# A four-stage transformer kernel: another order in the opening of its Mamba stage, in its chunk loop and in its experts' norm

### What is the reference?

```python
x = hidden_states                                     # 2 x 1024 x 256
# layer 0: Mamba mixer, gated MLP, MLP with table-lookup weights
z, xb, B, C, dt = split(rmsnorm(x, ln1_w) @ in_proj_w)  # 512, 128, 128, 512, 8 columns
xb, B, C = split(silu(causal_conv(concat(xb, B, C), taps=4)))
dt = softplus(dt + dt_bias);  A = -exp(A_log)
y = ssd_chunked(x_h * dt, dt * A, B, C)               # chunks of 128 tokens: masked decay
y = y + D * x_h                                       # products, and a state from chunk to chunk
x = x + rmsnorm(y * silu(z), norm_w) @ out_proj_w
x = x + (silu(rmsnorm(x) @ gate_w) * (rmsnorm(x) @ up_w)) @ down_w
x = x + lut_mlp(layernorm(x))
# layer 1: attention with 16 heads of 128, then 8 experts of which each token takes 2
x = x + attention(layernorm(x))
h = layernorm(x)
top2, weight = softmax(top_k(h @ router_weight.T + router_bias, 2))
out = x + sum(weight[e] * expert_e(h) for e in top2)
```

### What was edited?

Three parts.

1. **Opening of the Mamba stage.** The products of dt, its transposes and its sums are now issued between the first blocks of group 0. TensorE makes dt's columns of groups 0 and 1, then turns the last group of the norm, then block 0, dt of groups 2 and 3, dt's transposes, blocks 1 and 2, dt's sums, block 3, the decay rows, block 4, the mask, and blocks 6, 5 and 7. Blocks 8 and 9 (`held`) come behind the scores and decay rows of chunk 0. ScalarE and VectorE follow the same order; the scaling of the output weights and their rounding stand behind the first block's taps and the copies of dt.
2. **Chunk loop.** Gates left over from `late_of(n-1)` come ahead of `mix(n)` in all chunks.
3. **Experts' norm.** The statistics of the second batch's first group are issued in the attention's last section, the scaling of both groups is done by GpSimd (`apply_rows_gpsimd`, with mean and root as two columns), and each later step of the second batch comes one block earlier. `y` has four buffers, with three semaphores as before; a store waits for the one three back, and GpSimd issues a store ahead of the weights' subtraction.

```diff
+    def apply_rows_gpsimd(pool, i):
+        pool.drain()
+        pool.wait_ge(turned, KD * (first + min(i, GROUPS)))
+        m, r = moments[:, slot(i), :, :], root[:, slot(i), :]
+        for t in range(TG):
+            last = pool.tensor_scalar(rows_of(i, t), source[:, tile(i, t), :], m[:, t, 0:1], r[:, t:t + 1], ALU.subtract, ALU.mult)
+        last.then_inc(normed, 1)
...
-    opening = [(0, m) for m in range(IP)]
+    opening = [(0, m) for m in (0, 1, 2, 3, 4, 6, 5, 7)]
+    held = [(0, m) for m in (8, 9)]
...
+        dt_products(pe, 0)
+        dt_products(pe, 1)
+        turn_last(pe)
+        project((0, 0))
+        dt_products(pe, 2)
+        dt_products(pe, 3)
+        turn_dt(pe)
+        project((0, 1))
+        project((0, 2))
+        sum_steps(pe)
+        project((0, 3))
+        pe.wait_ge(done["sums_copied"], 1)
+        pe.wait_ge(done["cum_done"], 1)
+        pe.wait_ge(done["masks"], 4)
         decay_rows(0)
-        for block in opening:
-            project(block)
-            if block[1] == 0:
-                add_mask(0)
+        project((0, 4))
+        add_mask(0)
+        project((0, 6))
+        project((0, 5))
+        project((0, 7))
+        pe.wait_ge(*dma["out_split"])
         for n in range(TILES + 1):
             if n < TILES:
                 turn_and_scores(n)
             if n + 1 < TILES:
                 decay_rows(n + 1)
+            if n == 0:
+                for block in held:
+                    project(block)
...
(ScalarE)
+        copy_dt_rows(act, 0)
+        copy_dt_rows(act, 1)
+        take_conv((0, 0))
+        exp_rate(act)
+        copy_dt_rows(act, 2)
+        copy_dt_rows(act, 3)
+        scale_out(act)
+        exp_dt(act)
+        take_conv((0, 1))
+        take_conv((0, 2))
+        log_steps(act)
+        conv_tanh((0, 0))
+        split_sums(act)
+        conv_tanh((0, 1))
+        take_conv((0, 3))
         exp_rows(0)
...
(VectorE)
+        prep_weights(dve)
         dve.memset(state[:, :, :], 0.0).then_inc(done["state_done"], 1)
+        conv_taps((0, 0))
+        prep_out(dve)
+        prep_steps(dve)
+        conv_taps((0, 1))
+        prep_sums(dve)
+        conv_end((0, 0))
+        conv_taps((0, 2))
+        conv_end((0, 1))
+        conv_taps((0, 3))
+        conv_end((0, 2))
+        conv_taps((0, 4))
+        gate((0, 6))
+        conv_end((0, 3))
+        conv_taps((0, 5))
+        gate((0, 7))
+        conv_end((0, 4))
+        conv_end((0, 5))
...
-            if opens:
-                for block in gates(late_of(n - 1)):
-                    gate(block)
+            for block in gates(late_of(n - 1)):
+                gate(block)
             dve.drain()
             if n < TILES:
                 mix(n)
+            if n == 0:
+                for block in held:
+                    gate(block)
...
             if n:
                 take_variance(n - 1)
-            if not opens:
-                for block in gates(late_of(n - 1)):
-                    gate(block)
...
+    MOE_AT["last"][22].append(("moe_norm", 0))
...
-    XR, XS, YR, OR = 10, 4, 3, 4
+    XR, XS, YR, YS, OR = 10, 4, 4, 3, 4
...
-    LATE = {0: [("stats", 0)], 1: [("apply", 0), ("stats", 1)], 2: [("turn", 0), ("apply", 1)], 3: [("turn", 1)], 4: [("turn", 2)],
-            5: [("turn", 3), ("rows", 0)], 6: [("rows", 1)], 7: [("logits", 0), ("first", 0)], 8: [("second", 0)],
-            9: [("ranks", 0), ("blocks", 0)], 10: [("place", 0)], 11: [("weigh", 0), ("scatter", 0)],
-            12: [("experts", 0), ("scatter", 1)], **{11 + m: [("scatter", m)] for m in range(2, 8)}}
+    LATE = {0: [("apply", 0), ("stats", 1)], 1: [("apply", 1), ("turn", 0)], 2: [("turn", 1)], 3: [("turn", 2)],
+            4: [("turn", 3), ("rows", 0)], 5: [("rows", 1)], 6: [("logits", 0), ("first", 0)], 7: [("second", 0)],
+            8: [("ranks", 0), ("blocks", 0)], 9: [("place", 0)], 10: [("weigh", 0), ("scatter", 0)],
+            11: [("experts", 0), ("scatter", 1)], **{10 + m: [("scatter", m)] for m in range(2, 8)}}
...
+            if n >= YS:
+                pool.wait_ge(*stored(n - YS))
...
+            elif step == "apply":
+                if m == 0:
+                    pool.wait_ge(*attention["done"])
+                norm["apply_rows_gpsimd"](pool, GROUPS + HALF + m)
...
         for n in range(N):
+            if n >= 3:
+                store(n - 3)
             if FIRST <= n + FIRST_AHEAD < EXPERTS:
                 weights.low(pool, n + FIRST_AHEAD)
-            if n >= 3:
-                store(n - 3)
```

More of the change, by code:

```diff
@@ L774, in gate_at @@
         return block[0] * Z_BLOCKS + block[1] - XBC_BLOCKS
-    opening = [(0, m) for m in range(IP)]
-    ring = [*opening, *(user for n in range(TILES + 1) for user in early_of(n) + ([("out", n - 1)] if n else []) + late_of(n))]
+    opening = [(0, m) for m in (0, 1, 2, 3, 4, 6, 5, 7)]
+    held = [(0, m) for m in (8, 9)]
+    ring = [*opening, *held, *(user for n in range(TILES + 1) for user in early_of(n) + ([("out", n - 1)] if n else []) + late_of(n))]
     projects = [user for user in ring if user[0] != "out"]
@@ L1104, in feed @@
             act.activation(ff["down"][0][:, rows, :], ff["down_raw"][:, rows, :], ACT.Copy).then_inc(ff["down_hi"], 1)
[L1106 to L1115 removed]
+        act.wait_ge(done["prep"], 1)
+        copy_dt_rows(act, 0)
[13 more added lines that the diff above has]
+        take_conv((0, 3))
+        exp_rows(0)
+        conv_tanh((0, 2))
+        take_conv((0, 4))
+        gate_tanh((0, 6))
+        exp_decay(0)
+        conv_tanh((0, 3))
+        take_conv((0, 5))
+        conv_tanh((0, 4))
+        gate_tanh((0, 7))
+        conv_tanh((0, 5))
         for n in range(TILES + 1):
@@ L1920, in handle @@
                 routing.open_vector(dve, e["m"])
+            elif what == "moe_norm":
+                norm["stats"](dve, GROUPS + HALF + e["m"])
             elif what == "invert":
@@ L2398, in load_back @@
             if p == 0:
-                for n in range((b + 1) * J - YR, (b + 1) * J):
+                for n in range((b + 1) * J - YS, (b + 1) * J):
                     sp.wait_ge(*stored(n))
@@ L2637, in late @@
                 norm["stats"](dve, group)
-            elif step == "apply":
-                norm["apply"](dve, group)
             elif step == "turn":
```

98 lines of the change are left out of this document (41 added, 57 removed).

### What did one profiled run look like?

How to read it: one execution, slowest core, us unless ns; L and a number is a source line. 1 busy time by engine, 2 the same in 40 slices (tenths; PEclk the granted TensorE clock), 3 DMA queues, 4 the chain that set the end, 5 groups by cost and what they waited for, 6 DMA issues and landing times.

```text
span 1772.6 us, 30979 instructions
## 1 busy us (share of the span) xinstructions
PE 1580.7 (89%) x9482; PEld 1333.7 (75%) x9482; DVE 1212.2 (68%) x2679; ACT 981.2 (55%) x2094; POOL 625.0 (35%) x658
## 2 busy tenths in 40 slices
PE   3498998888999899999999988999999997988895
PEld 2366666777888788888888877788888886866784
DVE  6677654888856667666766674766666666768685
ACT  2465553555433566666666654656665665555453
POOL 5234355444334323322322222322223222545632
PEclk9799998999999999999999998999999999999998
DMA  4000011000100600000000000010000000232344
GB/s 114 1 1 1 1 48 60 19 12 7 22 1 1 162 25 25 24 0 24 24 24 0 6 19 25 1 36 14 24 24 13 11 24 7 80 119 71 116 137 137
DMA packets 78388, 64.60 MB, mean 36 GB/s; under 512 B 16656, under 2 KB 72704, under 8 KB 78288
## 3 DMA queue, kind: packets, MB, share of 16 engines
q1 hardware_dynamic: 74544, 53.08, 10.6%
q0 software_dynamic: 3744, 10.26, 1.6%
HBM read 44.89 MB, written 18.43 MB: 36 GB/s over the span
## 4 chain that ended last, share of the span: by engine, by line
PE 64%; DVE 18%; issue 6%; ACT 5%; DVEq 3%; POOL 3%; DMA 1%; POOLq 0%; ACTq 0%; SPq 0%
PE psum L54 10%; PE psum L55 9%; PE psum L56 9%; PE psum L1774 6%; PE psum L1787 4%; PE psum L1790 4%; PE psum L1788 4%; PE psum L1764 3%; PE psum L1766 3%; PE psum L1765 3%; DVE table_leaves L590 2%; DVE mamba_conv_sum L1156 2%; DVE attn_probs L1895 1%; DVE gated_hidden L463 1%; DVEq L459 1%
## 5 line engine op out<-in xcount | busy, mean ns | idle before, releaser
L1972 POOL TENSOR_SCALAR attn_probs<-attn_probs,attn_inverse 128x128 f32<-128x128 f32 (+7 forms) x256 | 191.6, 749 | 516.0 <-DVE attn_inverse L1923 515.8
L1845 ACT ACTIVATE attn_probs<-attn_probs,attn_neg_max 128x128 f32<-128x128 f32 (+7 forms) x256 | 198.5, 775 | 146.5 <-DVE attn_neg_max L1895 145.2
L1840 ACT ACTIVATE attn_pt_hi<-psum 128x512 fp32r<-128x512 f32 (+3 forms) x384 | 184.7, 482 | 162.4 <-PE psum L1774 162.2
L1891 DVE TENSOR_TENSOR attn_pt_lo<-psum,attn_pt_hi 128x512 fp32r<-128x512 f32 (+3 forms) x384 | 212.0, 553 | 43.5 <-ACT attn_pt_hi L1840 40.8
L1774 PE MATMUL psum<-ident,attn_probs 128*128 128x128 f32 x1152 | 191.9, 276 | 22.5 <-DVE x_tok L1931 11.8
L1895 DVE CUSTOM_DVE_ANT_0 attn_probs<-psum,attn_mask 128x128 f32<-128x128 f32 (+7 forms) x256 | 192.8, 754 | 13.6 <-PE psum L1766 4.7
L1787 PE MATMUL psum<-attn_pt_hi,attn_v_hi 128*128 128x512 f32 (+3 forms) x384 | 160.9, 419 | 22.3 <-DVE attn_pt_lo L1891 11.9
L1774 PEld LDWEIGHTS psum<-ident,attn_probs 128*128 128x128 f32 x1152 | 141.6, 141 | 48.1 <-DVE attn_pt_lo L1891 13.4
L1764 PE MATMUL psum<-attn_k_hi,attn_q_hi 128*128 128x512 f32 (+3 forms) x384 | 132.0, 344 | 3.7 <-DVE attn_neg_max L1895 3.5
L1790 PE MATMUL psum<-attn_pt_hi,attn_v_lo 128*128 128x512 f32 (+3 forms) x384 | 134.7, 351 | 0.0
L1788 PE MATMUL psum<-attn_pt_lo,attn_v_hi 128*128 128x512 f32 (+3 forms) x384 | 134.2, 349 | 0.0
(11 more groups left out here) (383 smaller groups left out, 4704.9 us busy)
## 6 DMA issues: line engine op xcount, KB each, us to landing
moe_xrow<-moe_slots_x SPq DMA_DIRECT2D x46, 129.0 KB, 2.1
moe_slots_x<-attn_z_raw SPq DMA_DIRECT2D x4, 1032.0 KB, 12.3
attn_qkv_raw<-in_L_attn_W_Q_dram SPq DMA_DIRECT2D x32, 128.0 KB, 2.2
attn_qkv_raw<-in_L_attn_W_K_dram SPq DMA_DIRECT2D x32, 128.0 KB, 2.6
attn_qkv_raw<-in_L_attn_W_V_dram SPq DMA_DIRECT2D x32, 128.0 KB, 2.6
attn_wo_raw<-in_L_attn_W_O_dram SPq DMA_DIRECT2D x16, 256.0 KB, 3.2
moe_weights_raw<-_L_ffn_gate_up_proj_dram SPq DMA_DIRECT2D x8, 512.0 KB, 4.8
x_in<-_attn_hidden_states_dram SPq DMA_DIRECT2D x4, 512.0 KB, 5.7
```

Source lines behind the costliest of these rows:

```text
L1845: act.activation(probs_view(e), probs_view(e), ACT.Exp, bias=stat(neg_max, e), scale=-1.0, accum_out=stat(sums, e)).then_inc(exp_done, 1)
L1891: dve.tensor_tensor(lo, work_view(e), hi.bitcast(F32), ALU.subtract).then_inc(work_done, 1)
L1972: pool.tensor_scalar(probs_view(e), probs_view(e), stat(inverse, e), 1.0, ALU.mult, ALU.mult).then_inc(probs_ready, 1)
```

### How long did it take before?

| what | value |
|---|---|
| median of 3 runs | 1780.62 us (1779.36 to 1780.88) |
| the profiled execution | 1774.34 us |
| its span | 1772.6 us |
| mean granted TensorE clock | 0.968 |
| TensorE busy | 1580.7 us (89%) |
| TensorE weight loads | 1333.7 us (75%) |
| VectorE busy | 1212.2 us (68%) |
| ScalarE busy | 981.2 us (55%) |
| GpSimd busy | 625.0 us (35%) |
| chain that ended last | TensorE 64%, VectorE 18%, issue 6%, ScalarE 5%, VectorE's sequencer 3%, GpSimd 3%, DMA 1% |

### Did it help?

Faster: a run takes 1.2% less time than it did.

| what | before | after |
|---|---|---|
| median | 1780.53 us (1779.36 to 1780.88, 4 runs) | 1758.36 us (1757.65 to 1759.70, 4 runs) |
| ratio of the runs | | 0.9877, 95% interval 0.986 to 0.9895 |
| profiled execution, its span | 1774.34, 1772.6 us | 1757.65, 1755.9 us |
| mean granted TensorE clock | 0.968 | 0.969 |
| TensorE, VectorE, GpSimd busy | 1580.7, 1212.2, 625.0 us | 1579.5, 1210.3, 636.5 us |

The change makes the kernel 22 us faster (19 to 25 by the interval); forecast were 20 (1760.6 us, range 1752 to 1774). The busy times of TensorE and VectorE fell by 1.2 and 1.9 us only: what went is mostly waiting. The two profiled executions differ by 16.7 us, less than the medians, since that of before was 6 us under its median and that of after 0.7.

A forecast was written before the change was run, and what follows sets the result against it. TensorE was taken to hold 64% of the chain of waits, VectorE 18%. Opening 5.3, gates 7.5 and experts 7.2 us sum to 20.0 us, bringing the median from 1780.62 to 1760.6 us, range 1752 to 1774.

The forecast's parts named there:

- the steps behind the running sums: Opening: VectorE's remaining taps, gates and ends after the sums at 63.9 us, put at 17.5 us, ending the convolutions at 81.4.
- the 0.2 on z: Attention's last section: the moved statistics' last small step can meet GpSimd's weight split and delay z by 0.2 us.
- Rival A: Opening: brings nothing, since dt's chain meets GpSimd twice, each up to 4.5 us; 1765.9 us, chance 0.2.
- rival D: Chunks 0 to 3: TensorE stays at its lower clock after the opening, making the kernel slower, 1793 us; chance 0.04.
- 6 x 1.3 = 7.8, of which I take -7.5: Chunk loop: TensorE's wait for a gate ahead of the output product, 1.3 us, goes in six chunks; -7.5 us taken.
- the lower bound of -10: Chunk loop: the gates gain up to 10 us, as chunk 6 ran at clock 0.90 and smaller gaps may keep the clock.
- Rival B: Chunk loop: the gates bring nothing, as the mixed product or ScalarE's decay is as late; 1768.1 us, chance 0.12.
- I take 2.7, the nearest row: Experts: GpSimd's scaling takes 2.7 us a group, four at the gated stage's 0.67 us; bounds 1.38 and 5.4.
- the bound of -2: Experts: only 2 us gained if the scaling holds the blocks and TensorE's in-order transposes wait; forecast was -7.2.
- Rival C: Experts: scatters don't move, as GpSimd's scaling is slow; only the statistics' 2.1 us remain; 1765.7 us, chance 0.1.
- are not what comes later: Experts, ahead of the scattered rows: a fourth y buffer lets ScalarE run one store ahead, so the blocks don't bound.
- the 0 taken for them: Experts: the second group's statistics beside GpSimd's scaling are not held up, 0 us taken out of 0 to 1.9.

The follow-up runs named there:

- e1: The kernel before with the opening's part of the change alone: ratio 0.9975 (0.9959 to 0.999) to the kernel before, -4.5 us.
- e3: The kernel before with the experts' norm part of the change alone: ratio 0.9966 (0.9953 to 0.9979) to the kernel before, -6.0 us.
- f2: The changed kernel with GpSimd's cast and subtraction of the gate weights moved from the opening behind chunks 3, 7 and 11: ratio 0.9848 to before, median 1752.35 us.
- e2: The kernel before with the chunk loop's gates part of the change alone: ratio 0.9942 (0.9926 to 0.9957) to the kernel before, -10.3 us.
- e4: The kernel before, unchanged, profiled once more: the profiled execution took 1776.75 us.
- f1: The changed kernel, unchanged, run again as the measure of its group: ratio 0.9868 (0.9845 to 0.989) to before, median 1755.39 us.
- g1: The changed kernel with three y buffers instead of four: ratio 0.9877 (0.986 to 0.9894) to before, median 1757.88 us.
- g3: f2 with the output weights' scaling and rounding taken off dt's chain and GpSimd's subtraction behind dt's last step: ratio 0.9844 to before, median 1752.45 us.
- f3: The changed kernel with the experts' scaling back on VectorE, all else as changed: ratio 0.9865 (0.9842 to 0.9888) to before, median 1753.92 us.
- g4: g3 with the experts' scaling back on VectorE as in f3: ratio 0.9816 (0.9801 to 0.9831) to before, median 1747.96 us.
- g2: The changed kernel with GpSimd's scaling by one column and a constant, mean not subtracted, one run only: 563 ns an instruction against 1248.

### Why was the prediction right, step by step?

**The whole.** 20 us forecast, 22 measured, and the sum of the parts alone 20.8. All three terms were off: the opening by 0.8 and the experts by 1.2 us too much, the gates by 2.8 too little (by the times of e1 to e3). That the sum comes out this close is luck in part. The forecast also kept the 6.3 us between the profiled execution and the median of before; after they were 0.7 apart, so the 1754.3 us written for a profiled execution became 1757.65. Two of its sums are slightly off: the steps behind the running sums add up to 17.8 us, not 17.5 (81.7 for 81.4), and 7.5 less the 0.2 on z is 7.3. Neither changes a reading.

**Opening: right, by its mechanism.** The forecast had one of dt's steps meet GpSimd's 4.49 us subtraction and end with it: VectorE's L854 did, and f2 shows the cause by taking GpSimd's work away. L851's 0.96 us beside the cast weren't in the forecast; the steps behind the long meeting took 1.3 us instead of 1.9. dt's end, the last convolution and the gain (5.3 forecast, 4.5 by e1, whose interval is 1.8 to 7.3) followed. Rival A, nothing won, is out. What was missed is small: from the last convolution to the mask product it took 9.9 us where before took 8.6 (86.6 to 95.23). The transposes at 81.11 begin behind a wait at the lower clock, and the projections from 84.86 are still at 0.43 us each, where before the same products had been through that by 90.4 us. It is rival D's mechanism in small; by 90 us the clock was back, and chunks 1 and 6 have 1.00. The Trainium skill, page "TensorE: Matmul & The Clock Gate", section "HAM oscillation — how this bites in real kernels", says that bursts parted by waits begin slow each time; the trace agrees, with 0.43 us a product from 61.75 us behind a wait of 11.89, from 75.37 behind 3.63, and from 84.86 in the burst that began behind 2.81; the products from 66.85 and 88.67 are at 0.23 again.

**Gates: right in kind, the term mis-sized.** "6 x 1.3 = 7.8, of which I take -7.5" set all six waits at that of the row read, 1.30 us. Chunks 5 and 6 had 2.08 us each, so the six were 9.4 us. The rest is the clock: chunk 6 of before ran at 0.90 and has 1.00 in e2 and after. From one start of the skip products to the next, chunks 6 and 10 gained 2.9 and 2.0 us where their waits were 2.1 and 1.3. The measured 10.3 us (7.7 to 13.2) lie just beyond the lower bound of -10, which had named this. Rival B is out.

**Experts: the step that failed is the scaling's duration.** "I take 2.7, the nearest row" for a group on GpSimd; it is 5.09 and 4.83 us. The upper bound, 5.4, would have been right. The mechanism written beside the bound of -2, that the scaling holds the blocks and TensorE's in-order transposes wait for it, is what the trace shows: 3.52 us at 1578.03. From the first transposes (blocks 0 and 1, back to back) to those of block 45, the last, the traces have:

| kernels | us |
|---|---|
| before, e4, e1, e2 | 169.5, 171.0, 169.8, 169.7 |
| part 3 as changed: e3, after, f1, f2, g1, g3 | 165.7, 166.2, 165.9, 165.3, 165.8, 165.5 |
| scaling on VectorE: f3, g4 | 163.3, 163.2 |
| scaling with one column: g2 | 162.3 |

So part 3 is worth 4.3 us in this stretch (the means, 170.0 less 165.7), 6.0 by e3's time with an interval of 3.7 to 8.4, and g2 comes to 7.7, which is near the 7.2 that were forecast with a fast scaling; its rows are routed otherwise, so it only supports this. The slow scaling shows ahead of block 3: VectorE begins it 1.9 us sooner against the stage's start, where the forecast had 4.8. From there on its chain held: the tags came 5.0 us sooner, 3.1 more than block 3 where 2.7 were forecast, the last scatter 5.6, and GpSimd's DMAs at 1.27 us each set the time of block 23. That the blocks "are not what comes later" was true, and cost something: TensorE got there earlier, waited 2.85 us instead of 1.08, and began block 23 at the lower clock: 4.4 to 4.5 us to the next block in the kernels of the second line but g1, 2.9 in the first and third but e4. The statistics beside GpSimd's scaling took 1.41 us as ever, so the 0 taken for them was right. The Trainium skill, page "SBUF — State Buffer", section "Who interferes with whom", gives 0 for such a pair, and the trace agrees (1.41 us at 1574.04, beside the scaling that began at 1572.89). Rival C's end, 2.1 us, is excluded by e3's interval, though the slow scaling that it is built on came.

**What stays open.** Why g4 is 4.5 us under g3 while f3 is 1.5 under f1: the traces give 2.3 and 2.6 us for the stage, and the rest may be the runs' spread. Of part 3, the share of the earlier statistics and that of the steps one block sooner were not tried apart.

### What carries over to other kernels?

A long instruction of GpSimd beside a chain of short ones on VectorE can cost the chain up to its own length (4.43 us for 0.29 in the changed kernel). Look in the trace for a short instruction that ends with a long one, and move the long one to a stretch that doesn't bound the kernel (f2, g3). When work is moved to another engine, take the duration of the very form (1248 ns, not 674), or the upper bound; and try whether moving the step in time alone does it (f3). A gap of TensorE costs its length, and in some places products at half the clock behind it: 1.5 us more behind six of the waits ahead of block 23, nothing behind others as long.

### What was not expected of the hardware?

- GpSimd's 128x256 `tensor_scalar` takes 563 ns as two products with one per-partition column and a constant, and 1248 ns as a subtraction and a product with two columns. VectorE takes 1.38 us for four of the latter.
- During that scaling VectorE's operations with all operands in SBUF nearly kept their time (L2732 0.42 us at 1577.29, within the scaling from 1572.89 to 1577.98; L2736 once 0.62 for 0.43, at 1573.33), while beside GpSimd's two-input subtractions they wait for its end (L2732 again, 1.04 to 2.03 us between 1588 and 1602, and the 4.43 us of L854). Its one-input cast held L851 too (0.96 us), but not the reciprocal ahead of it, which takes one input (0.94 us at 51.22, 0.95 in before without the cast), and the subtraction at 1586 didn't hold an operation with an input in PSUM (L2703, 0.69 us at 1586.95, as at 1579.89). So the prediction's "an operation of VectorE with all operands in SBUF waits until GpSimd's instruction ends" is too wide: the kinds of both instructions count. Which property of them decides isn't shown.
- Ahead of block 23 TensorE waits for rows. Behind waits of 1.08 (before), 1.97 (e2), 2.08 (f3), 2.11 (e1) and 2.15 us (g4) it took 2.9 us to the next block; behind 2.21 (g3), 2.22 (f2), 2.34 (g2), 2.61 (f1), 2.76 (e3) and 2.85 us (after) 4.4 to 4.5, with products at 0.43 us. Only e4, 2.04 us and then 4.2, doesn't fit in. Elsewhere the length of the wait doesn't decide it: behind one and the same wait of 2.67 us in attention the clock was 1.00 in before (610.6 to 613.6 us) and 0.63 in after (596.2 to 599.2), and behind 1.97 us in before it was 0.50 (439.1 to 441.1).
